# Four raw buffers for the expert tiles' weights, and ScalarE's activations ahead of the rounding of coming weights

### What is the reference?

```python
h = relu(x @ eW1[e] + eb1[e])      # 256 -> 256, for each token and each of its 3 experts e
y = h @ eW2[e] + eb2[e]            # 256 -> 256
out = x + shared(x) + sum_over_experts(weight[e] * y)
```

### Which lines change?

During the expert loop the two halves of VW, a buffer that holds other things before and after it, serve as two more raw buffers, so that the load of tile j waits for the low part of tile j-4, not j-2. The counts on the load semaphores follow. ScalarE does the ReLU and rounding of tile j+1 before it waits for the weights of tile j+3. Three pairs of semaphores are merged to make room for two new ones.

```diff
-RAW_SLOTS, W_SLOTS, W3_SLOTS = 2, 4, 3
+RAW_SLOTS, RAW1_SLOTS, W_SLOTS, W3_SLOTS = 2, 4, 4, 3
...
+        raw1 = [raw[0][:], raw[1][:], VW[:, 0, 0:CW], VW[:, 1, 0:CW]]
...
+        def raw_at(g):
+
+            j = g - C_L1
+            if 0 <= j < TILES1:
+                i, turn = j % RAW1_SLOTS, j // RAW1_SLOTS + 1
+                return raw1[i], raw_in[i](0, turn + (C_L1 // RAW_SLOTS if i < RAW_SLOTS else 0))
+            return raw[g % RAW_SLOTS][:], raw_in[g % RAW_SLOTS](0, raw_turn(g))
...
+            def expert_weights(j):
+                e1 = sp.value_load(tab[0:1, 0, j:j + 1], min_val=0, max_val=ROUTED - 1)
+                if j < RAW_SLOTS:
+                    sp.wait_ge(*w_ready(0, C_L1 + j + 1 - RAW_SLOTS))
+                elif j < RAW1_SLOTS:
+                    sp.wait_ge(*wbot_ready(PAIRS - 1, 2))
+                else:
+                    sp.wait_ge(*w_ready(0, C_L1 + j + 1 - RAW1_SLOTS))
+                sp.dma_start(raw1[j % RAW1_SLOTS][:, 0:1024 + KD], A["l1e"][bass.ds(e1, 1)]
+                             ).then_inc(raw_in[j % RAW1_SLOTS].sem, 16)
+
             for j in range(TILES1):
-                e1 = sp.value_load(tab[0:1, 0, j:j + 1], min_val=0, max_val=ROUTED - 1)
                 row1 = sp.value_load(tab[0:1, 1, j:j + 1], min_val=0, max_val=ROWS1 - SLOTS1)
...
-                chunk(C_L1 + j, A["l1e"][bass.ds(e1, 1)], 1024 + KD)
+                expert_weights(j)
...
-                nc.gpsimd.tensor_tensor(w_lo[s][:, 0:n], raw[g % 2][:, 0:n], w_hi[s][:, 0:n].bitcast(F32),
+                nc.gpsimd.tensor_tensor(w_lo[s][:, 0:n], raw_at(g)[0][:, 0:n], w_hi[s][:, 0:n].bitcast(F32),
                                         ALU.subtract).then_inc(w_ready.sem, 1)
...
-                if j + 3 < TILES1:
-                    i, g = j + 3, C_L1 + j + 3
-                    if i >= 4:
-                        act.wait_ge(*e1_hi(0, i - 3))
-                    act.wait_ge(*raw_in[g % 2](0, g // 2 + 1))
-                    nc.scalar.activation(eb[:, i % 4, :], raw[g % 2][:, 1024:1024 + KD],
-                                         ACT.Copy).then_inc(eb_ready.sem, 1)
-                    split_hi(g)
                 if 0 <= j + 1 < TILES1:
...
                     nc.scalar.activation(hid_hi[i % 2][:, 0, :], hbank[i % 2][:], ACT.Copy).then_inc(e1_hi.sem, 1)
+                if j + 3 < TILES1:
+                    i, g = j + 3, C_L1 + j + 3
+                    if i >= 4:
+                        act.wait_ge(*e1_hi(0, i - 3))
+                    src, loaded = raw_at(g)
+                    act.wait_ge(*loaded)
+                    nc.scalar.activation(eb[:, i % 4, :], src[:, 1024:1024 + KD],
+                                         ACT.Copy).then_inc(eb_ready.sem, 1)
+                    split_hi(g)
```

More of the change, by code:

```diff
@@ L202, in build @@
         l1w_in = sig("l1w_in", 0, 16)
-        raw_in = [sig(f"raw_in{i}", 0, 16) for i in range(RAW_SLOTS)]
+        raw_in = [sig(f"raw_in{i}", 0, 16) for i in range(RAW1_SLOTS)]
         w_hi_ready = sig("w_hi_ready", 0)
@@ L216, in build @@
         wbot_ready = sig("wbot_ready", 2)
-        l1c_ready, l1c_hi, l1c_h = (sig(n, 4) for n in ("l1c_ready", "l1c_hi", "l1c_h"))
         rows_ready, rows_sb = (sig(n, 4) for n in ("rows_ready", "rows_sb"))
@@ L239, in build @@
         hA_ready, hA_hi, hA = (sig(n, 2) for n in ("hA_ready", "hA_hi", "hA"))
-        l2c_ready, l2c_hi, l2c_h, l2c_x = (sig(n, 4) for n in ("l2c_ready", "l2c_hi", "l2c_h", "l2c_x"))
+        l2c_x = sig("l2c_x", 4)
         sc_ready, sc_sb, sel_ready, sig_exp, wtok_ready, wbc_ready, wbc_sb = (
@@ L258, in build @@
         acc3T_ready, x_final = (sig("acc3T_ready", 2), sig("x_final", 2))
+        l1c_ready, l2c_ready = sig_then("l1c_ready", 4, "l2c_ready", 4)
+        l1c_hi, l2c_hi = sig_then("l1c_hi", 4, "l2c_hi", 4)
+        l1c_h, l2c_h = sig_then("l1c_h", 4, "l2c_h", 4)
         up_ready, g3_ready = sig_then("up_ready", 8, "g3_ready", TILES3)
@@ L340, in grow, with raw_turn @@
             return vrows[:, r, :] if u == 0 else vrows[:, 12 + r, :] if r < 4 else acc[r // 4 - 1][:, r % 4, :]
+        raw1 = [raw[0][:], raw[1][:], VW[:, 0, 0:CW], VW[:, 1, 0:CW]]
+        raw1_turns = (TILES1 + RAW1_SLOTS - RAW_SLOTS) // RAW1_SLOTS
+        def raw_turn(g):
+            if g < C_L1:
+                return g // RAW_SLOTS + 1
+            return C_L1 // RAW_SLOTS + raw1_turns + (g - C_L1 - TILES1) // RAW_SLOTS + 1
+        def raw_at(g):
[4 more added lines that the diff above has]
+            return raw[g % RAW_SLOTS][:], raw_in[g % RAW_SLOTS](0, raw_turn(g))
         def slots1(a, row):
@@ L489, in split @@
                 else:
-                    pool.wait_ge(*raw_in[g % 2](0, g // 2 + 1))
+                    pool.wait_ge(*raw_in[g % 2](0, raw_turn(g)))
                     pool.wait_ge(*w_begun(0, g - 1))
@@ L1095, in split_hi @@
             def split_hi(g):
-                n = A["widths"][g]
-                act.wait_ge(*raw_in[g % 2](0, g // 2 + 1))
+                n, (src, loaded) = A["widths"][g], raw_at(g)
+                act.wait_ge(*loaded)
                 act.wait_ge(*w_begun(0, g - 1))
-                nc.scalar.activation(w_hi[g % W_SLOTS][:, 0:n], raw[g % 2][:, 0:n], ACT.Copy).then_inc(w_hi_act.sem, 1)
+                nc.scalar.activation(w_hi[g % W_SLOTS][:, 0:n], src[:, 0:n], ACT.Copy).then_inc(w_hi_act.sem, 1)
             for it in range(PAIRS):
@@ L1234, in _ @@
                     if it == PAIRS - 1 and m >= 6:
-                        act.wait_ge(*raw_in[m - 6](0, CHUNKS // 2 + 1))
+                        act.wait_ge(*raw_in[m - 6](0, raw_turn(CHUNKS)))
                         act.wait_ge(*f2_down(it, 4 * (m - 6) + 4))
@@ L1246, in dense_hi @@
             def dense_hi(n):
-                act.wait_ge(*raw_in[n % 2](0, (CHUNKS + n) // 2 + 1))
+                act.wait_ge(*raw_in[n % 2](0, raw_turn(CHUNKS + n)))
                 if n < W3_SLOTS:
```

### What does the profiler show before the change?

How to read it: one execution, slowest core, us unless ns; L and a number is a source line. 1 busy time by engine, 2 the same in 40 slices (tenths; PEclk the granted TensorE clock), 3 DMA queues, 4 the chain that set the end, 5 groups by cost and what they waited for, 6 DMA issues and landing times.

```text
span 1652.4 us, 18474 instructions
## 1 busy us (share of the span) xinstructions
PE 1330.1 (80%) x6484; PEld 1118.2 (68%) x6484; DVE 1064.1 (64%) x1881; ACT 550.7 (33%) x871; POOL 721.3 (44%) x342
## 2 busy tenths in 40 slices
PE   5999889998984888449598888987889889966628
PEld 4898676897764777437477777766677677755416
DVE  7598666598662544257664323589569955995984
ACT  2302213202213676304244435434443344322001
POOL 3320114520035555566123433477547644763552
PEclk9898988797977999869899999999999999977858
DMA  5300002300036888523111322221222222100001
GB/s 168 138 27 13 26 26 80 99 26 1 1 105 219 232 248 238 168 82 96 35 47 43 117 77 77 77 77 58 70 71 83 70 71 71 64 13 26 26 25 38
DMA packets 53099, 133.45 MB, mean 81 GB/s; under 512 B 6528, under 2 KB 30096, under 8 KB 52880
## 3 DMA queue, kind: packets, MB, share of 16 engines
q1 hardware_dynamic: 45168, 114.58, 22.1%
q0 software_dynamic: 4608, 12.59, 2.4%
q10 hardware_dynamic: 3232, 5.11, 0.9%
HBM read 109.97 MB, written 22.28 MB: 80 GB/s over the span
## 4 chain that ended last, share of the span: by engine, by line
PE 42%; DVE 22%; POOL 13%; issue 10%; ACT 6%; DMA 6%; SPq 0%; ACTq 0%; DVEq 0%; POOLq 0%
PE bank L357 13%; PE bank L361 12%; PE bank L360 12%; DMA raw<-in_l1e 5%; POOL w_lo L549 4%; DVE G L379 3%; POOL VW L379 3%; DVE bank L1856 2%; ACT w_hi L1252 2%; DVE acc L1880 2%; POOL w_lo L496 2%; POOL xs L504 2%; DVE F L1880 1%; PE bank L679 1%; POOL w_last L496 1%
## 5 line engine op out<-in xcount | busy, mean ns | idle before, releaser
L549 POOL TENSOR_TENSOR w_lo<-raw,w_hi 128x1536 fp32r<-128x1536 f32 x48 | 168.8, 3517 | 282.7 <-ACT w_hi L1252 260.7
L357 PE MATMUL bank<-x_hi,w_hi 128*128 128x512 f32 (+1 forms) x560 | 224.5, 401 | 78.1 <-POOL w_lo L549 37.7
L360 PE MATMUL bank<-x_lo,w_hi 128*128 128x512 f32 (+1 forms) x560 | 216.5, 387 | 0.0
L361 PE MATMUL bank<-x_hi,w_lo 128*128 128x512 f32 (+1 forms) x560 | 216.0, 386 | 0.0
L357 PEld LDWEIGHTS bank<-x_hi,w_hi 128*128 128x128 f32 x560 | 112.4, 201 | 110.8 <-POOL w_lo L549 48.1
L496 POOL TENSOR_TENSOR w_lo<-raw,w_hi 128x1024 fp32r<-128x1024 f32 (+2 forms) x57 | 140.0, 2456 | 83.4 <-ACT w_hi L1099 81.6
L357 PE MATMUL bank<-hid_hi,w_hi 128*128 128x512 f32 x328 | 133.2, 406 | 20.1 <-DVE hid_lo L1705 9.1
L493 POOL CAST w_hi<-raw 128x1024 fp32r<-128x1024 f32 (+2 forms) x21 | 22.7, 1079 | 262.3 <-issue 206.7
L360 PE MATMUL bank<-hid_lo,w_hi 128*128 128x512 f32 x328 | 131.1, 400 | 0.0
L361 PE MATMUL bank<-hid_hi,w_lo 128*128 128x512 f32 x328 | 130.8, 399 | 0.0
L361 PEld LDWEIGHTS bank<-x_hi,w_lo 128*128 128x128 f32 x560 | 111.9, 200 | 20.2
(11 more groups left out here) (398 smaller groups left out, 3568.8 us busy)
## 6 DMA issues: line engine op xcount, KB each, us to landing
raw<-in_skill SPq DMA_DIRECT2D x32, 768.0 KB, 4.2
raw<-in_l1e SPq DMA_DIRECT2D x38, 513.0 KB, 4.7
raw<-in_shared SPq DMA_DIRECT2D x16, 768.0 KB, 4.2
base<-xs SPq DMA_DIRECT2D x38, 256.0 KB, 3.6
ys<-F SPq DMA_DIRECT2D x38, 256.0 KB, 5.1
K<-in_l3e SPq DMA_DIRECT2D x16, 512.0 KB, 3.6
raw<-in_l0c SPq DMA_DIRECT2D x12, 512.0 KB, 3.7
raw<-in_qkv SPq DMA_DIRECT2D x8, 768.0 KB, 4.7
```

The source lines that it names most:

```text
L357: i = nc.tensor.matmul(out, sh, mh, start=first, stop=False)
L360: nc.tensor.matmul(out, sh, ml, start=False, stop=False)
L361: return nc.tensor.matmul(out, sl, mh, start=False, stop=last)
L549: nc.gpsimd.tensor_tensor(w_lo[n % W3_SLOTS][:], raw[n % 2][:], w_hi[n % W3_SLOTS][:].bitcast(F32), ALU.subtract).then_inc(w_ready.sem, 1)
```

### What were the times without the change?

| | |
|---|---|
| time, median of 3 (lowest to highest) | 1653.46 us (1649.92 to 1655.11) |
| profiled execution, its own time | 1654.2 us |
| its span | 1652.4 us |
| busy: PE, VectorE, ScalarE, GpSimd | 1330.1, 1064.1, 550.7, 721.3 us |
| raw<-in_l1e, 38 loads of 513.0 KB, issue to landing (median) | 4.7 us |
| DMA raw<-in_l1e in the chain that ended last | 5% of the span |

### Faster or slower?

Faster: a run takes 1.4% less time than it did.

The kernel with the change takes 1629.49 us (median of 4 runs, 1626.82 to 1634.56), the kernel before 1652.16 us (median of 4 runs beside it); the ratio is 0.986, 95% interval 0.9833 to 0.9887. The span of the profiled execution went from 1652.4 to 1627.7 us, 24.7 us less.

A forecast was written before the change was run, and what follows sets the result against it. The prediction took the raw-buffer ring to bound the expert loop before, and DMA and PE after, at 3.8 us a tile; 37 x (4.31 - 3.8) = 19 us off 1653.5 gave 1634.5 us, between 1625 and 1645.

The forecast's parts named there:

- The ring through the raw buffers: Expert loop: low part frees a buffer, next load, high part, low part again; 8.24 us for two tiles with two buffers.
- With four buffers the loop runs at its busiest resource: Expert loop: the ring serves four tiles, about 2.1 us each, so the busiest resource bounds it; 3.8 us a tile taken.
- moving the activations: ScalarE in the expert loop: activations ahead of the rounding can go before a wait for a load; no size given.
- The size of the floor: Expert loop: about 3.6 to 3.7 us a tile, of DMA and PE alike; 3.8 us taken for some unevenness.
- PE's 3.44 us a tile: PE's busy time in the expert loop over 640 to 660 us, 15.96 / 20 x 4.31.
- one period of 3.60 us between PE's transposes: Expert loop, weights early: PE's transposes of two tiles in turn began at 608.32 and 611.92 us.
- The term 37 x (4.31 - 3.8) = 19 us: Whole gain, from the expert loop: 4.31 us a tile falling to 3.8, giving 19 us off 1653.5.
- The way to no gain: Expert loop: DMA engines, 85% busy at 239 GB/s, deliver no more; about 1651 us; within 0.3% given 0.07.
- The gain reaches the end in full: After the expert loop: its end releases the gathers and next layer, so the loop's gain should reach the end in full.

### Why was the forecast right, and where its steps were off?

The outcome first: the change makes the kernel 1.4% faster (ratio 0.986, 0.9833 to 0.9887), because the expert loop no longer waits for the loads of its weights. A tile takes 3.40 us in place of 4.33 us, PE is busy 69.84 of 70 us there, and the loop is 26.4 us shorter. The forecast was 1634.5 us, with 19 us off; 22.7 us came off. Point by point:

- **The ring through the raw buffers sets the pace.** Right. It was said that the load of a tile's weights (4.36 us), ScalarE's high part of them (1.04 us) and GpSimd's low part (2.39 us) follow one another, 8.24 us for two tiles, as each load waits for the low part that frees its buffer. With two buffers and only ScalarE's order changed, a tile still took 4.35 us and the kernel 0.9987 of its time (0.9971 to 1.0003). With the change cut to three buffers it took 3.39 us a tile, like four: 8.24 / 3 = 2.75 us is below what PE needs.
- **With four buffers the loop runs at its busiest resource.** Right for the change as a whole but for 0.09 us a tile, wrong for the buffers, to which it was credited; moving the activations was named as an extra without a price. The four buffers alone came to 3.86 us a tile, half of the way. There a second ring took over, 11.24 us over three tiles: load, rounding of the weights, ReLU, VectorE's low part and copy, the store that waits for that copy in SyncE's queue, and the next load behind it. With the buffers alone and each store put one tile later the loop took 3.31 us a tile, with the old order of ScalarE: the ring then spans four tiles. By the program's order the new order does the same: the ReLU on which the load of tile n hangs stands behind the rounding of tile n-4's weights, not of tile n-3's. That the order works in this way is argued from the program; that the ring was the cause is shown by the later store.
- **The last 0.09 us a tile.** The change stays at 3.40 us where the buffers with the later store reach 3.31. The traces show a third ring, which the forecast did not see and which the new order itself closes: first product of a tile, its ReLU and rounding, then on ScalarE the high part of the weights of the tile two further on, GpSimd's low part of these, and their first product, 6.76 us for two tiles (602.46 to 609.22 us), the product beginning 0.05 us after the low part is done. PE's busy time did not show it, as its records overlap (one product begins every 0.12 us and lasts 0.28 us). With the old order and the later store the low part was ready 2.2 us before its product. This is read from the two traces; no run was made to break this ring alone.
- **The size of the floor.** Too high. PE's 3.44 us a tile, read from its busy time, came close to the 3.40 us of the change, in part by luck: PE alone needs no more than 3.31 us, as the buffers with the later store show, and the rest is the third ring. But the floor was put at 3.6 to 3.7 us, from the DMA engines' share (0.85 x 4.31 us = 3.66 us) and from one period of 3.60 us between PE's transposes, and then rounded up to 3.8. That period had a wait of 0.2 us of PE for the activations' low part in it. And the share is not work that stays the same: at 239 GB/s it was 0.85, in the change 0.97 at 308 GB/s, and with every load widened by half 1.01 at 349 GB/s. The term 37 x (4.31 - 3.8) = 19 us came to 37 x 0.69 = 25.4 us, from the low part of tile 0 to that of tile 37 (159.2 us before, 133.8 us after, so 3.62 us a tile in place of 3.8 with the loop's start in it).
- **The way to no gain, that the DMA engines deliver no more.** It did not happen: 308 GB/s in place of 239.
- **The gain reaches the end in full.** Right: what follows the loop took 0.9 us less. That 24.7 us of the 26.4 came off the span is due to an entry into the loop that was 2.7 us later. Across the runs the first low part lay between 512.8 and 519.1 us (530.7 with the widened loads) without a pattern by kernel; what moves it stays open.

The Trainium skill, on the page "Perfetto Trace Analysis", section "Identifying the Most-Contended Engine", says to judge DMA by HBM utilization, the throughput it reaches, and not by its busy share, which misleads with 16 engines. The traces agree: from the kernel before to the change with wider loads the share rose by a sixth, from 0.87 to 1.01, while the bytes per second rose by two fifths, from 248 to 349 GB/s, each over 570 to 640 us.

Not tried was whether the later store would give the change anything; by the reading of the third ring, which has no store in it, it would give little. Without the new order, four buffers and the later store took 1621.41 us (1618.31 to 1623.44), the change on the same chip 1629.27 us (1626.57 to 1632.97): the buffers needed one more tile of distance, and the later store gave it without the third ring.

### What carries over to other kernels?

When a ring through a buffer is the pace, look for the next ring before crediting more buffers with the whole gain: follow the load's issue back through the program of the engine that issues it, to what stands ahead of it there (here a store that waits for an output) and to what that waits for. One more buffer was enough for the first ring, and one tile of distance, in the store or in ScalarE's order, for the second. Of the two, the later store gave more here: putting the weights behind the activations closed a ring of its own with PE. Take the floor from the engine that works all the time once the waits are gone, not from a share of the DMA engines measured while loads were waiting; and where PE's records overlap, look also at what each first product begins right behind, since a hold of 0.1 us a tile did not show as idle time here.

### What did the runs show of the hardware?

The DMA engines' busy share can stand close to 1 while there is still room for more bytes: 248 GB/s at 0.87, 308 at 0.97, 349 at 1.01. A transfer takes longer under that traffic, though. The rows of a tile, 256 KB in every run, took 3.6 us to landing in the median before, 4.5 us in the change and 6.4 us beside the wider loads; the loads of weights took 4.7 us at 513 KB before, 5.1 us in the change, and 6.9 us at 768 KB.
